# A graph layer with an expert feed-forward on one core: short records in the expert queues, rows fetched by token

## The diff under test

Routing: a queue entry is now a record of 12 numbers (48 bytes) without the 256 features. A partition takes eight neighbouring tokens instead of tokens 128 apart, so that x, `agg` and the output move in pieces of 8, 4 and 8 KB. `agg` goes through an fp16 identity matmul into PSUM, and DVE adds it to x from there. The gate's bias comes by a matmul too. Ranking takes 23 small matmuls instead of 9. DVE takes the choice two steps late and the slots three steps late (before: one and two), with fewer operations. The split of the first expert's weights moves from DVE to POOL, the numbering of tokens from DVE to ACT. There are eight buffers for rows instead of four.

Experts: SP loads records; POOL gathers the unit's rows from the output by token number, three units ahead (four indirect DMAs of 128 rows); ACT copies rows and record into one of four buffers (`hold`). DVE normalises unit u+2 behind the middle of unit u. PE waits for the turned input inside the second layer of the unit before, and no longer for `relu_done` in the first two blocks of a unit.

```diff
-                sp.dma_start(xt[:, r % 2], x[bass.ds(b, STEP), :].rearrange("(g p) d -> p g d", p=P))\
+                sp.dma_start(x1[:, r], x[bass.ds(b, STEP), :].rearrange("(p g) d -> p g d", g=G))\
...
-                        in_=pay[:, r, g, :], in_offset=None, bounds_check=E * QUEUE - 1, oob_is_err=False,
+                        in_=rec[:, r, g, :], in_offset=None, bounds_check=E * QUEUE - 1, oob_is_err=False,
...
+            def aggregate(i, r):
+                s = RING * i + r
+                pe.wait_ge(agg_loaded[r % AGGS], 16 * ((RING // AGGS) * i + r // AGGS + 1))
+                if not (isinstance(i, int) and s == 0):
+                    pe.wait_ge(x1_ready, s)
+                for g in range(G):
+                    last = pe.matmul(ps_A[:, g, :], ident16[:], at[:, r % AGGS, g, :], start=True, stop=True)
+                last.then_inc(agg_up, 1)
...
-                pe.matmul(ranks[:, 0:G, :], before[:], hot[:, q], start=True, stop=False, skip_group_check=True)
                 for g in range(G):
-                    last = pe.matmul(ranks[:, g + 1:G + 1, :], ones[:],
-                                     hot[:, q, g, :].unsqueeze(1).broadcast_to([P, G - g, E]),
+                    pe.matmul(ranks[:, 0:g + 1, :], before[:],
+                              hot[:, q, g, :].unsqueeze(1).broadcast_to([P, g + 1, E]),
+                              start=(g == 0), stop=False, skip_group_check=True)
+                for g in range(G - 1):
+                    pe.matmul(ranks[:, g + 1:G, :], upto[:], ...)
+                for g in range(G):
+                    last = pe.matmul(ranks[:, G, :], ones[:], hot[:, q, g, :], ...)
...
+                    pe.matmul(logits, ident[:], gb[:].unsqueeze(1).broadcast_to([P, G, E]),
+                              start=True, stop=False, skip_group_check=True)
...
+                aggregate(*((i, r + 2) if r + 2 < RING else (i + 1, r + 2 - RING)))
+                turn(i, r, 0)
+                turn(i, r, 1)
+                gate(i, r, 0)
+                turn(i, r, 2)
+                gate(i, r, 1)
+                turn(i, r, 3)
+                gate(i, r, 2)
+                rank(*before_of(i, r, 1))
+                gate(i, r, 3)
...
-                v.tensor_tensor(pay[:, r, :, 0:D], xt[:, q], at[:, q], ALU.add).then_inc(x1_ready, 1)
+                v.tensor_tensor(x1[:, r], ps_A[:], x1[:, r], ALU.add).then_inc(x1_ready, 1)
...
+                if not (isinstance(i, int) and s < 2):
+                    choice(*before_of(i, r, 2))
+                if not (isinstance(i, int) and s < 3):
+                    slot(*before_of(i, r, 3))
...
+            def gather(u):                                     # run_experts, POOL
+                pool.wait_ge(rec_loaded, 16 * (u + 1))
+                pool.wait_ge(kept, u + SEED["kept"])
+                for s in range(SUB):
+                    pool.indirect_dma_start(
+                        out=x1[:, s, :], out_offset=None, in_=out[:, :],
+                        in_offset=bass.IndirectOffsetOnAxis(ap=rec[:, s, TOKEN:TOKEN + 1].bitcast(I32), axis=0),
+                        bounds_check=N - 1, oob_is_err=False,
+                    ).then_inc(gathered, 16)
...
+                    gather(u + LEAD)                           # LEAD = 3, KEEP = 4
                     pool.wait_ge(y_ready, u + 1 + SEED["y_ready"])
...
+            def hold(u):                                       # ACT
+                act.wait_ge(gathered, 16 * SUB * (u + 1))
+                act.wait_ge(y_ready, u + (1 - KEEP + SEED["y_ready"]))
+                act.activation(own[:, u % KEEP], rec[:], ACT.Copy)
+                act.activation(keep[:, u % KEEP], x1[:], ACT.Copy).then_inc(kept, 1)
...
                     upper(u + 1)
+                    hold(u + 2)
...
-                    normalise(u + 1)                           # DVE, head of unit u
...
                     lower(u + 1)
+                    normalise(u + 2)
...
-                    pe.wait_ge(x_ready, u + 1)                 # PE, head of unit u
...
-                        pe.wait_ge(relu_done, KF * u + (f - 1 + SEED["relu_done"]))
+                        if f >= 2:
+                            pe.wait_ge(relu_done, KF * u + (f - 1))
...
                         pe.wait_ge(hid_ready, KF * u + (f + 1 + SEED["hid_ready"]))
+                        if f == KF - 2:
+                            pe.wait_ge(x_ready, u + 2)
```

More of the change, by code:

```diff
@@ L36 @@
 FLAG = float(1 << 20)
-MEAN, RSTD, TOKEN, LOGIT = 256, 257, 258, 259
-RING = 4
+MEAN, RSTD, TOKEN, LOGIT = 0, 1, 2, 3
+RING = 8
+AGGS = 4
 class Count:
@@ L394, in route_tokens @@
     REPEATED = S * STEP - N
-    assert LAST % RING == 0
+    assert LAST % RING == 0 and RING % AGGS == 0 and S // RING >= 3
     def base_of(i, r):
@@ L460, in route_tokens @@
     pool_set = sem("t_pool_set")
-    loaded = [sem(f"t_loaded{r}") for r in range(2)]
+    vector_set = sem("t_vector_set")
+    x_loaded = [sem(f"x_loaded{r}") for r in range(RING)]
+    agg_loaded = [sem(f"agg_loaded{r}") for r in range(AGGS)]
+    agg_up = sem("agg_up")
     x1_ready = sem("x1_ready")
@@ L475, in route_tokens @@
     step = sem("t_step")
-    step_b = sem("t_step_b")
+    scaled = sem("t_scaled")
+    chosen = sem("t_chosen")
+    placed = sem("t_placed")
     BANKS = G * KD * P // 512
     PER_BANK = G * KD // BANKS
+    LEAD = 3
     with nc.Block() as block:
@@ L489, in load @@
                 s = RING * i + r
-                if not (isinstance(i, int) and s < 2):
-                    sp.wait_ge(x1_ready, s - 1)
                 b = base_of(i, r)
-                sp.dma_start(xt[:, r % 2], x[bass.ds(b, STEP), :].rearrange("(g p) d -> p g d", p=P))\
[L495 to L499, removed]
+                if not (isinstance(i, int) and s < AGGS):
+                    sp.wait_ge(agg_up, s + 1 - AGGS)
+                    sp.nop(nofuse=True)
@@ new lines, in load @@
+                sp.dma_start(at[:, r % AGGS], agg[bass.ds(b, STEP), :].rearrange("(p g) d -> p g d", g=G))\
+                    .then_inc(agg_loaded[r % AGGS], 16)
+                if not (isinstance(i, int) and i == 0):
+                    sp.wait_ge(out_written[r], 16 * i)
+                    sp.nop(nofuse=True)
+                    sp.wait_ge(h_ready, BANKS * (s + 1 - RING))
+                    sp.nop(nofuse=True)
+                sp.dma_start(x1[:, r], x[bass.ds(b, STEP), :].rearrange("(p g) d -> p g d", g=G))\
+                    .then_inc(x_loaded[r], 16)
@@ L500, in store @@
+            def store(i, r):
                 sp.wait_ge(x1_ready, RING * i + r + 1)
-                sp.dma_start(out[bass.ds(b, STEP), :].rearrange("(g p) d -> p g d", p=P), pay[:, r, :, 0:D])\
+                sp.nop(nofuse=True)
+                sp.dma_start(out[bass.ds(base_of(i, r), STEP), :].rearrange("(p g) d -> p g d", g=G), x1[:, r])\
                     .then_inc(out_written[r], 16)
[L504 to L514, removed]
+            def body(i, r):
+                if not (isinstance(i, int) and RING * i + r < LEAD):
+                    store(*before_of(i, r, LEAD))
+                load(i, r)
+            steps(sp, S, RING, body)
@@ L515, in _ @@
             n = S // RING
-            load(n, 0)
-            store(n - 1, RING - 1, base_of(n - 1, RING - 1))
+            for back in range(LEAD - 1, 0, -1):
+                store(*before_of(n, 0, back))
             sp.wait_ge(out_written[RING - 1], 16 * n)
-            store(n, 0, base_of(n, 0))
+            store(n, 0)
             for r in range(RING):
@@ L549, in _, with deviation, number @@
         def _(act):
+            act.wait_ge(vector_set, 1)
+            def deviation(i, r):
+                s = RING * i + r
+                act.wait_ge(stats_ready, s + 1)
+                act.activation(std[:, r % 2, :], rec[:, r, :, RSTD], ACT.Sqrt, bias=eps[:, 0:1])\
+                    .then_inc(std_ready, 1)
+            def number(i, r):
+                s = RING * i + r
+                q = r % 2
+                last_step = isinstance(i, int) and s == LAST
+                if not (isinstance(i, int) and i == 0):
+                    act.wait_ge(sent[r], 16 * G * i)
+                if not (isinstance(i, int) and s == 0):
+                    act.wait_ge(token_next, s)
+                act.activation(rec[:, r, :, TOKEN].bitcast(I32), token[:, q, :], ACT.Identity,
+                               bias=repeat[:, 0:1] if last_step else 0.0)
+                act.activation(token[:, 1 - q, :], token[:, q, :], ACT.Identity, bias=stride[:, 0:1])\
+                    .then_inc(token_next, 1)
             def body(i, r):
@@ L552, in body @@
                 q = r % 2
-                act.wait_ge(stats_ready, s + 1)
-                act.activation(std[:, q, :], mv[:, q, :, 1], ACT.Sqrt, bias=eps[:, 0:1]).then_inc(std_ready, 1)
+                number(i, r)
                 act.wait_ge(norm_ready, s + 1)
@@ L559, in body, with normalise @@
                 act.nop(nofuse=True)
```

(209 more changed lines are left out.)

207 lines of the change are left out of this document (96 added, 111 removed).

## What the kernel has to compute

```python
x = x + segment_sum(layernorm(x).fp16[dst] * weight.fp16, src)      # edge stage: fp16 sums "agg"
h = layernorm(x)
logits = h @ gate_w + gate_b                                        # 8 experts
idx, prb = argmax, max of softmax(logits)
pos = rank of the token among those of its expert; kept = pos < C
y = (relu(h @ w1[idx] + b1[idx]) @ w2[idx] + b2[idx]) * prb * kept
x = x + nan_to_num(y)
```

## Where the time went without the edit

| what | value |
|---|---|
| median of 3 runs | 3412.09 us (3408.93 to 3413.13) |
| the profiled execution | 3410.6 us, span 3408.8 us |
| busy, share of the span | PE 83%, DVE 66%, POOL 52%, ACT 45% |
| mean granted TensorE clock | 0.832 of full speed |
| direct transfers (q1) | 228.71 MB in 228,208 packets |
| indirect transfers (q0) | 145.22 MB in 77,728 packets |

### Its profile

How to read it: one execution, slowest core, us unless ns; L and a number is a source line. 1 busy time by engine, 2 the same in 40 slices (tenths; PEclk the granted TensorE clock), 3 DMA queues, 4 the chain that set the end, 5 groups by cost and what they waited for, 6 DMA issues and landing times.

```text
span 3408.8 us, 59978 instructions
## 1 busy us (share of the span) xinstructions
PE 2837.3 (83%) x18806; PEld 2610.9 (77%) x18807; DVE 2243.1 (66%) x5836; ACT 1533.4 (45%) x2638; POOL 1765.4 (52%) x1183
## 2 busy tenths in 40 slices
PE   5633433278898884999999999999999999999997
PEld 4523433278888883998988998898999899998987
DVE  7644543377777764676766677666676667766766
ACT  3321211155555552554554454445455445544553
POOL 6788888657777773334334333434333343334323
PEclk8766666655555556999999999999999999999999
DMA  9544444399999973112111111111211211111110
GB/s 382 150 70 77 75 78 90 46 298 311 310 313 292 284 231 114 50 60 68 55 51 63 50 49 57 62 60 50 66 47 44 65 63 49 47 52 46 49 45 32
DMA packets 306018, 374.93 MB, mean 110 GB/s; under 512 B 34887, under 2 KB 266340, under 8 KB 302608
## 3 DMA queue, kind: packets, MB, share of 16 engines
q1 hardware_dynamic: 228208, 228.71, 21.8%
q0 software_dynamic: 77728, 145.22, 15.3%
HBM read 185.42 MB, written 196.46 MB: 112 GB/s over the span
## 4 chain that ended last, share of the span: by engine, by line
PE 56%; DVE 4%; issue 2%; DVEq 0%; DMA 0%; SPq 0%; ACT 0%; POOL 0%; POOLq 0%; ACTq 0%
PE u_Y L1182 28%; PE u_H L1171 25%; PE u_T L1154 3%; DVE y L1111 1%; DVE yo L1130 1%; DVE yo L1127 1%; DVE y L1116 0%; DVE hn L1079 0%; DVE low L1121 0%; DVE hlo L1099 0%; DVE yo L1125 0%; DMA slots<-blank 0%; DMA u_pay<-slots 0%; DVE scales L1074 0%; DVEq L1079 0%
## 5 line engine op out<-in xcount | busy, mean ns | idle before, releaser
L1011 POOL DMA_INDIRECT out_x<-yo,u_token x348 | 669.0, 1922 | 1267.6 <-DVE yo L1132 1185.7
L1182 PE MATMUL u_Y<-whi,hhi 128*128 128x256 f32 x2784 | 786.9, 283 | 1.9 <-DVE hlo L1099 1.9
L1047 ACT ACTIVATE hm<-u_H,b1e 128x512 f32<-128x512 f32 (+1 forms) x736 | 488.3, 663 | 646.6 <-PE u_H L1171 634.0
L1182 PE MATMUL u_Y<-wlo,hhi 128*128 128x256 f32 x2784 | 777.9, 279 | 0.0
L1182 PE MATMUL u_Y<-whi,hlo 128*128 128x256 f32 x2784 | 777.5, 279 | 0.0
L1171 PE MATMUL u_H<-xhi,whi 128*128 128x512 f32 (+1 forms) x1472 | 564.1, 383 | 7.8 <-issue 5.3
L1171 PE MATMUL u_H<-xhi,wlo 128*128 128x512 f32 (+1 forms) x1472 | 562.6, 382 | 0.0
L1171 PE MATMUL u_H<-xlo,whi 128*128 128x512 f32 (+1 forms) x1472 | 560.6, 381 | 0.0
L540 POOL DMA_INDIRECT slots<-pay,slot_i x392 | 454.3, 1159 | 159.2 <-issue 122.6
L1182 PEld LDWEIGHTS u_Y<-whi,hhi 128*128 128x128 f32 x2784 | 530.3, 190 | 2.1 <-DVE hlo L1099 2.1
L1182 PEld LDWEIGHTS u_Y<-wlo,hhi 128*128 128x128 f32 x2784 | 531.0, 191 | 0.0
(11 more groups left out here) (137 smaller groups left out, 3917.5 us busy)
## 6 DMA issues: line engine op xcount, KB each, us to landing
xt<-in_x SPq DMA_DIRECT2D x49, 1024.0 KB
out_x<-pay SPq DMA_DIRECT2D x49, 1024.0 KB, 5.8
u_pay<-slots SPq DMA_DIRECT2D x93, 534.0 KB, 3.8
agg<-zeros SPq DMA_DIRECT2D x25, 1024.0 KB, 20.5
at<-agg SPq DMA_DIRECT2D x49, 512.0 KB
raw<-in_L_ffn_w POOLq DMA_DIRECT2D x14, 1024.0 KB, 6.4
src_row<-in_src SPq DMA_DIRECT2D x25, 512.0 KB, 4.5
slots<-blank SPq DMA_DIRECT2D x8, 801.0 KB, 4.9
```

What stands on the lines that cost most here:

```text
L1011: pool.indirect_dma_start(out=out[:, :], out_offset=bass.IndirectOffsetOnAxis(ap=token[:, s:s + 1], axis=0), in_=yo[:, s, :], in_offset=No ...
L1047: act.activation(hm[:, f, cols], ps_H[:, f % 2, cols], ACT.Relu, bias=b1e[:, f:f + 1])\
L1182: last = pe.matmul(ps_Y[:, s, 0:D], a[:, f, rows], w2_at(w, buf, f), start=(f == 0 and j == 0), stop=(f == KF - 1 and j == 2))
```

## A guess before measuring

The prediction took PE to bound routing steps once transfers left the path, with its clock rising in part of them. It summed 3412 - 35 (routing) - 65 (experts) - 7 (split) to about 3305 us, range 3190 to 3420.

## Timing with the edit

Run time went up by 7.9%.

The changed kernel takes 3681.97 us (median of 8 runs, 3661.91 to 3684.9) against 3411.66 us: slower by 7.9%, ratio 1.0786 (1.0769 to 1.0803). The profiled execution has a span of 3673.9 us. (A correction to the text on the change: a record has 11 numbers, 44 bytes.)

A forecast was written before the change was run, and what follows sets the result against it.

The forecast's parts named there:

- the transfers would leave the path: Routing: short records and long pieces take the transfers, busy 0.97 of the time before, off the path.
- What then bounds a step is PE: Routing: with the transfers off the path, PE bounds a step and gets 2.1, 0.8 and 0.4 us more matmul work.
- The sum: Routing, PE at the low clock without idle time: 12.5 - 1.8 + 3.3 = 14.0 us a step.
- the dense run of new matmuls: Routing: new matmuls ahead of eight transposes raise PE's clock in part of the steps only, giving 11.8 us a step.
- The 11.8 us foretold for a step: Routing: expected step time with the clock raised in part of the steps, against 12.5 us before.
- The 35 us foretold for routing: Routing: saving from 49 steps, each 0.7 us shorter.
- 65 us were to be won: Expert stage: normalising two units ahead removes nearly all of PE's 55 + 5 us of waits; heads without waits add a little.
- The part on waits: Expert stage: PE's 55 us waiting for normalised rows, in 16 places, and 5 us of issue nearly all go.
- 7 us saved: Start of routing: the split of the weights leaves DVE, an estimated saving of 7 us.
- The strongest way to the other side: Clock 0.50 throughout routing, 14.0 us a step (73 us more), no expert gain: about 3485 us; slower overall given 0.14.

## Looking back

### Why the prediction was wrong

Forecast were 3305 us, faster; measured were 3682, slower. The main cause is a ring of waits in the routing stage. DVE works in the order of the program, and its choice of experts for an older step stands behind the wait for the square root of the newest one (the standard deviation that normalising needs), which ACT takes only behind copies of the step between; PE's next matmuls for the gate need that choice. A step rose from 11.88 to 15.90 us, 48 x 4.02 = 193 of the 265 us between the profiled executions, and PE idled about 3.3 us in each. Moving one statement on DVE, the choice ahead of the wait, brought the step to 11.58 us and the kernel from 3682 to 3471; moving only the square root forward on ACT brought 10.76 us and 3432.

- That the transfers would leave the path was right: their share in routing fell from 0.97 to 0.48.
- "What then bounds a step is PE" is the step that failed. The sum took the 1.8 us of idle time off PE's step and added the new matmuls, as if PE would find all its inputs ready. The diff showed the new order on DVE and ACT, but the forecast put the waits that follow from it at nothing: it did not go once round from the gate to the choice, to the reciprocal, to the square root, to the copies and back to PE. With the ring open the sentence is true: PE is then busy for 394 or 389 of 400 us.
- That the dense run of new matmuls would lift the clock in part of the steps was right: the granted clock in routing was 0.57 with the ring, 0.64 with the early square root, and 0.50 where the identity matmuls were left out. The 11.8 us foretold for a step lie close to the 11.58 and 10.76 measured with the ring cut.
- The 35 us foretold for routing were mis-sized all the same. The 12.5 us of a step before, and the 1.8 us of idle time in it, were read from one step; the mean of 48 steps is 11.88, so that 11.8 us would have saved 4 us. That 11.8 lies close to what was measured with the ring cut is therefore partly luck.
- In the expert stage 65 us were to be won, and 37 were lost. The part on waits was sound: the half units got 26 us shorter in sum (nine of them, 168.4 to 142.1), about 40% of what was foretold. Eight half units had waited 4.1 us each for the normalised rows; the same number now waits 2.0 us each for the lower part of the hidden activations, a wait that the sum had put at nothing. What was not foreseen is that the change in tiles ahead of the hidden activations moves these in SBUF: each second-layer matmul took 7 ns more, 82 full units grew from 22.76 to 23.30 us, 44 us. With 64 unused bytes in front of the moved tiles the matmuls had their old length again, and the kernel took 3633 us.
- The remaining 19 us of the expert stage lie in a few single units, most in those just behind a change of expert, where the weights' split on POOL holds DVE (below). POOL does that split there in both kernels. In the kernel before it held three subtractions of DVE for 4.1 us each at these places, and PE waited for none of them; in the changed kernel it held two pairs for 13.3 and 13.5 us, and PE then idled 5.2 and 5.4 us. Why the split now meets them at a worse moment was not tested.
- The split moved off DVE at the start of routing was booked as 7 us saved; the first square root came 10 us later. On DVE the split took 6.7 us (2.29 and 4.42); on POOL it held two small operations of DVE for 12.3 us (3.54 and 8.78), and PE's first matmul of the stage waited for the operation behind them. No run tested this alone.
- The strongest way to the other side was put as a clock of 0.50 throughout and no gain in the experts, 3485 us. Its direction was right, its mechanism not: the clock did rise, and the loss in routing was idle time.
- With the square root moved forward and the unused bytes put in, 3392 us are left, 0.7% below the kernel before. The design wins a little; some 36 us more between the stages (+10 at the start of routing, +26 ahead of the experts, each within 1 us the same with both edits) eat part of it. Part of the 26 is again an operation that stands late on its engine: in the changed kernel PE had turned the first unit's rows by 1541.95 us, but ACT took them only at 1549.12, behind its copy of the second unit's rows, whose transfer it waited for; PE idled 12.0 us. No run tested that order.

### What to carry to other kernels

When a change shifts work by steps on one engine, write down for one steady step what each engine waits for in its program's order, and follow every buffer's reader back to its writer: here the steps grew by 193 us while a late operation stood behind a newer step's wait, and with that wait ended early the operation was as late and PE was busy for 389 of 400 us. All engines and the transfers well under full can be the sign of such a ring, and moving one statement tests it. After a change in what is allocated, compare the length of untouched instructions before looking for a new wait.

### What the runs showed of the hardware

The place of tiles in SBUF changed the time of matmuls with 256 columns in fp32r: 276 to 277 ns with the hidden activations' upper part (`hhi`) at byte 161,952 or 160,160 of a partition, 283 to 284 ns at 160,096, with the weights in one place. Their lower part and the other tiles behind moved with it, so which of them counts is open. The first layer's matmuls, with 512 columns, did not follow: its inputs moved by the same distance, and a full unit's first layer went from 11.78 to 11.70 us.

A long GpSimd operation holds up small ones on VectorE. At the start of the changed kernel's routing, the split of the weights on POOL and 128x8 operations on DVE, which elsewhere take 0.2 us:

```profile
681.53 3.59 POOL L555 CAST whi<-raw 128x4096 fp32r<-128x4096 f32 x1
681.60 3.54 DVE L733 TENSOR_SCALAR stale<-fresh 128x8 f32<-128x8 f16 x1 [0.88 <-POOL upto L551]
...
685.20 8.80 POOL L557 TENSOR_TENSOR wlo<-raw,whi 128x4096 fp32r<-128x4096 f32 x1
685.25 8.78 DVE L736 TENSOR_SCALAR prefer<-expert 128x8 f32<-128x8 f32 x1
```

and at a change of expert, DVE and then POOL, two subtractions that take 0.6 us each in other units:

```profile
1813.43 13.31 DVE L1221 TENSOR_TENSOR hlo<-hm,hhi 128x512 fp32r<-128x512 f32 x2 [0.21 <-ACT hhi L1169]
```

```profile
1813.23 3.60 POOL L1076 CAST whi<-raw 128x4096 fp32r<-128x4096 f32 x1 [3.02 <-issue]
1816.91 9.28 POOL L1078 TENSOR_TENSOR wlo<-raw,whi 128x4096 fp32r<-128x4096 f32 x1
```

That unit took 30.84 us instead of 23.30. The Trainium skill ("SBUF — State Buffer", "SBUF: two separate sides") says that the two engines share a pair of ports which, where the DVE operation runs in a two-port mode or has two inputs in SBUF, one of them holds for a whole instruction while the other is blocked; the trace agrees, the DVE operations end with the POOL ones to 0.05 us in the first case, and the subtractions of the second have two such inputs. So moving the split from DVE to POOL did not take it off DVE's path.

The clock granted to TensorE differed with the work at nearly the same busy share (389 to 394 of 400 us): 0.57 and 0.64 of full speed in routing with eight 256-column identity matmuls ahead of eight transposes, 0.50, the lower of its two levels, without them.
